# Attention on one core: three PSUM places for scores and units, one for results, and a new order at block and pair ends

## The chip, the cores and the metric

The kernel runs on all 8 cores of one Trainium2 chip, each with its own element of the batch; the cores don't talk to each other. The metric is the device time in microseconds of the slowest core, the median of several executions. A core has TensorE (PE in the profile; PEld is its weight load), VectorE (DVE), ScalarE (ACT), GpSimd (POOL) and SyncE (SP, which here only issues DMAs). Each works through its own instructions in order and waits at semaphores for the others.

## The reference

One transformer layer on x of [8, 2048, 1024]: attention with 16 heads of 64, then a feed-forward part whose inputs and weights are rounded in blocks of 16 to a 4-bit grid.

```python
x = x + attn(layernorm(x), Wq, bq, Wk, bk, Wv, bv, Wo, bo)   # rotary q, k; causal softmax
x = x + ffn(layernorm(x), w_gate, w_up, w_down)              # fp4_linear thrice, silu(gate) * up
def fp4_linear(x, w):
    return jnp.einsum('bsk,nk->bsn', fp4_quant_dequant(x), fp4_quant_dequant(w))
```

## The kernel before

A core handles 2048 tokens. Four stages follow each other. First, layernorm, transposes, the V projection of the first four pairs of heads and q and k of pair 0 (to about 100 us). Second, attention, pair of heads by pair of heads, eight of them (100 to 627 us). Third, the output product with the residual and the second layernorm's sums (to about 726 us). Fourth, the feed-forward part.

During attention VectorE also rounds the feed-forward weights ("chunks": 68 of 128 x 1024 numbers, six VectorE operations each: the maximum L300, a reciprocal L312, a product L317, two magic-number sums L330 and L335, and the output L340, with a small guard on GpSimd at L306 and an Abs on ScalarE at L322). The rounded chunks go through DMA transposes, to DRAM or straight to their place.

Attention of a pair runs over 40 steps: four query blocks of 512 (`qb` 0 to 3), and for each the key blocks `kc` of 128 up to the diagonal, 4, 8, 12 and 16 of them. A step is: scores of both heads (L933, with the causal mask by a second matmul at L940 on the four diagonal steps of a block), the exponential on ScalarE into a ring of six tiles PT (L959), and the products with V and with a matrix of ones, which gives the denominators (L977). Products follow their scores by two steps (`lag`). At the end of a block ScalarE copies the results and the denominators out of PSUM (`od_evict`, L993 and L996).

Between the steps of a pair stand units, groups of eight matmuls: at the eight steps named in `HALF` a quarter of q or of k of the next pair (`qk_half`, L689, copied out with the bias at L700), and in pairs 0 to 3 at the steps of `V_AT` a part of the V projection of the last four pairs (`v_proj`, L660, copied out at L668). When the last quarter of q or k is out, four DMAs swap its rows (`swap`) and three VectorE operations apply the rotation (`rope`, L731, L733, L734); the next pair's scores wait for it.

PSUM is four tiles PS[0] to PS[3] of 128 x 1024 floats, two banks each. Before the change PS[0] and PS[1] are places for scores and units in turn (`ring`), and PS[2] and PS[3] hold the results of blocks in turn (`od`). A place is asked for again two scores or units later, and then waits for the exponential or copy that empties it (`sc_free`).

The order of each engine is fixed when the program is built. TensorE's is that of the code. ScalarE's copies and Abs are tasks (`act_later`) that a small planner with estimated costs and clocks puts between the exponentials (`act_before`, `act_until`), or that are forced by name (`act_need`). VectorE's chunk operations are placed the same way (`dve_later`, `dve_until`, `dve_need`), and `w_max` paces the chunks by the step of attention.

The last pair (pair 7) has no units. At its step 2 it releases the loads of the output weights, and from step 8 on those of x (`last_pair`).

## Time and profile before

| | us |
|---|---|
| median of 3 executions (1259.91, 1262.16, 1290.05) | 1262.16 |
| profiled execution | 1270.63 |
| its span on core 4, the slowest | 1268.7 |
| spans of cores 0 to 3 | 1244.9, 1240.9, 1240.1, 1259.5 |
| spans of cores 4 to 7 | 1268.7, 1253.1, 1258.9, 1242.8 |
| busy on core 4: PE, DVE, ACT, POOL | 1075.4, 1010.6, 765.5, 142.0 |
| mean granted TensorE clock, core 4 and core 3 | 0.961, 0.966 |

The page of the profile has shares of the whole span, which average over stages with different limits. For a change in attention the view by stretch of time is of use, the windows: busy time of each engine in each stretch, the granted clock of TensorE as a share of 2.4 GHz, and the share of time that the 16 DMA engines are busy. The stretches are cut at the first exponential of pair 0, of pair 4 and of pair 7, at the last product, and at the first matmul of the feed-forward part. The view of waits adds up, for each pair of waiting line and releasing line, how long the engine stood still. In the timeline a row is a start, a duration, and in brackets the idle time ahead of it with what ended it.

### The profile page before, as it was taken

What the parts mean: (1) busy time and instruction counts of PE and PEld (TensorE: products, weight loads), DVE (VectorE), ACT (ScalarE), POOL (GpSimd) and SP (SyncE); (2) the same over time, 40 slices, a digit from 0 to 9 for tenths busy, and PEclk for the clock granted to TensorE, in tenths of its full rate; (3) what the DMA queues carried; (4) which work ended last, traced back from release to release, by engine and by line L of the source; (5) the groups of instructions that cost most, each with busy time, mean ns of one, the idle gap of its engine ahead of it and who ended that gap; (6) DMA issues with size and microseconds to landing.
All of it is one profiled execution on the core that took longest, in us unless ns stands there. A gap on an engine that the chain in (4) does not pass through costs nothing.

```text
span 1268.7 us, 18197 instructions; the slowest of 8 cores (1240.1 to 1268.7 us)
## 1 busy us (share of the span) xinstructions
PE 1075.4 (85%) x6112; PEld 451.4 (36%) x6112; DVE 1010.6 (80%) x1067; ACT 765.5 (60%) x1000; POOL 142.0 (11%) x229
## 2 busy tenths in 40 slices
PE   1898888988988788875799379999999999999996
PEld 0342223333322232221233135444444444444443
DVE  4597887678896989996874478889988888888875
ACT  3577878887887888886754454444444444444442
POOL 1001110111111020212310000000000000000000
PEclk9899999999998999997899679999999999999999
DMA  8947666757678584658899610000000000000000
GB/s 215 257 103 156 148 138 142 161 137 167 136 168 175 114 169 114 163 134 225 186 221 194 267 46 33 22 30 34 26 25 34 34 34 34 34 34 35 17 17 34
DMA packets 110747, 139.94 MB, mean 110 GB/s; under 512 B 77536, under 2 KB 81856, under 8 KB 109760
## 3 DMA queue, kind: packets, MB, share of 16 engines
q1 hardware_dynamic: 99248, 105.09, 32.8%
q0 software_dynamic: 9680, 27.40, 10.7%
q10 hardware_dynamic: 1728, 6.29, 1.7%
q8 instruction: 50, 0.82, 0.3%
q14 instruction: 41, 0.34, 0.1%
HBM read 96.29 MB, written 27.13 MB: 97 GB/s over the span
## 4 chain that ended last, share of the span: by engine, by line
DVE 32%; PE 23%; issue 16%; ACT 12%; DMA 12%; POOL 3%; SPq 1%; DVEq 1%; ACTq 0%; POOLq 0%
PE ps L689 5%; PE ps L977 5%; DVE h_u L317 4%; DVE h_u L1349 4%; DMA dn<-den 3%; PE ps L1318 3%; PE ps L933 3%; DVE sm_bm L300 3%; DVE h_u L330 3%; DVE h_y L335 3%; ACT h_y L322 2%; ACT PT L959 2%; PE ps L660 2%; DMA qx<-wd 2%; DVE qx L330 2%
## 5 line engine op out<-in xcount | busy, mean ns | idle before, releaser
L959 ACT ACTIVATE PT<-ps,nb 128x1024 bf16<-128x1024 f32 (+1 forms) x320 | 302.3, 992 | 13.3 <-PE ps L933 6.6
L322 ACT ACTIVATE h_y<-h_u 128x1024 f32<-128x1024 f32 (+1 forms) x48 | 47.3, 986 | 246.3 <-DVE h_u L317 246.3
L1318 PE MATMUL ps<-wgT,xqT 128*128 128x512 bf16 (+1 forms) x768 | 172.2, 368 | 6.3 <-ACT h_u L1340 4.7
L1318 PE MATMUL ps<-wuT,xqT 128*128 128x512 bf16 (+1 forms) x768 | 169.5, 364 | 0.0
L933 PE MATMUL ps<-qk 64*128 64x512 bf16 (+3 forms) x640 | 118.2, 361 | 59.2 <-ACT PT L959 34.4
L1362 PE MATMUL ps<-wdT,hqT 128*128 128x512 bf16 x704 | 161.1, 381 | 6.3 <-ACT hqT L1291 6.3
L689 PE MATMUL ps<-xlT,wqk 128*128 128x512 bf16 x512 | 128.8, 397 | 25.4 <-ACT PT L959 24.2
L977 PE MATMUL ps<-PT,vat 128*64 128x512 bf16 (+3 forms) x640 | 122.6, 380 | 1.6 <-ACT PT L959 1.2
L977 PE MATMUL ps<-PT,ones 128*64 128x512 bf16 (+3 forms) x640 | 115.4, 358 | 0.0
L1318 PEld LDWEIGHTS ps<-wuT,xqT 128*128 128x128 bf16 x768 | 75.9, 99 | 79.0 <-issue 3.7
L1318 PEld LDWEIGHTS ps<-wgT,xqT 128*128 128x128 bf16 x768 | 74.0, 99 | 78.2 <-issue 11.0
L330 DVE SCALAR_TENSOR_TENSOR qx<-qy,qx 128x1024 f32<-128x1024 f32 (+1 forms) x68 | 80.6, 1186 | 26.1 <-ACT qy L322 26.0
L933 PEld LDWEIGHTS ps<-qk 64*128 64x128 bf16 x640 | 35.4, 93 | 183.3 <-issue 182.2
L1362 PEld LDWEIGHTS ps<-wdT,hqT 128*128 128x128 bf16 x704 | 68.5, 98 | 86.4 <-issue 8.5
L306 POOL TENSOR_SCALAR qs_bmc<-qs_bm 128x64 f32<-128x64 f32 (+1 forms) x68 | 51.8, 761 | 384.8 <-DVE qs_bm L300 335.9
L306 POOL TENSOR_SCALAR sm_bmc<-sm_bm 128x64 f32<-128x64 f32 (+1 forms) x64 | 38.1, 595 | 505.2 <-DVE sm_bm L300 505.2
L340 DVE SCALAR_TENSOR_TENSOR qq<-qy,qs_bmc 128x1024 bf16<-128x1024 f32 (+1 forms) x68 | 80.1, 1179 | 14.4 <-DMA wgT<-qq 10.9
L300 DVE TENSOR_REDUCE qs_bm<-qx 128x64 f32<-128x1024 f32 (+1 forms) x68 | 80.1, 1178 | 12.5 <-DMA qx<-wd 7.5
L1143 PE MATMUL ps<-wo_b,vat 128*128 128x512 bf16 x256 | 64.4, 397 | 24.1 <-DVE x_t L1161 21.3
L322 ACT ACTIVATE qy<-qx 128x1024 f32<-128x1024 f32 (+1 forms) x68 | 70.5, 1037 | 23.6 <-DVE qx L317 23.4
L317 DVE TENSOR_TENSOR qx<-qx,qs_bm 128x1024 f32<-128x1024 f32 (+1 forms) x68 | 80.9, 1189 | 4.2
L335 DVE SCALAR_TENSOR_TENSOR qy<-qy,qx 128x1024 f32<-128x1024 f32 (+1 forms) x68 | 80.5, 1185 | 3.3
(91 smaller groups left out, 1511.3 us busy)
## 6 DMA issues: line engine op xcount, KB each, us to landing
qx<-wu SPq DMA_DIRECT2D x22, 512.0 KB, 3.7
qx<-wg SPq DMA_DIRECT2D x22, 512.0 KB, 4.3
x_a<-x SPq DMA_DIRECT2D x16, 512.0 KB, 17.1
qx<-wd SPq DMA_DIRECT2D x16, 512.0 KB, 5.2
x_t<-x POOLq DMA_DIRECT2D x16, 512.0 KB, 11.7
out<-x_t SPq DMA_DIRECT2D x16, 512.0 KB, 2.6
sw<-qk SPq DMA_DIRECT2D x56, 128.0 KB, 2.7
rb<-rscr POOLq DMA_DIRECT2D x28, 256.0 KB, 5.2
```

What stands on the lines that cost most here:

```text
L300: return dve((lambda v: v.tensor_reduce(sm[0][:, 0:F // 16], blk(u.ap(), F), AX.X, Alu.max, apply_absolute_value=True)), waits)
L306: return sch.add("gpsimd", (lambda g: g.tensor_scalar(sm[1][:, 0:nb], sm[0][:, 0:nb], 6e-12, 1.0 / UNIT, Alu.max, Alu.mult)), waits=[(sDVE ...
L317: return dve((lambda v: v.tensor_tensor(blk(u.ap(), F), blk(u.ap(), F), bc16(sm[0], F), Alu.mult)), [(sDVE, v3)])
L322: return act((lambda c: c.activation(y[:, 0:F], u[:, 0:F], AFT.Abs, scale=2.0 ** 22)), [(sDVE, v4)] + list(y_free))
L330: return dve((lambda v: v.scalar_tensor_tensor(u[:, 0:F], y[:, 0:F], MAGIC, u[:, 0:F], Alu.max, Alu.add)), [(sACT, a5)])
L335: return dve((lambda v: v.scalar_tensor_tensor(y[:, 0:F], y[:, 0:F], MAGIC, u[:, 0:F], Alu.max, Alu.subtract)), [(sDVE, v6)])
L689: ins = te.matmul(PS[k].ap()[:, 0:512], wqk[p % 2].ap()[:, kc, which * 128:which * 128 + 128], xlT.ap()[:, kc, tb * 512:(tb + 1) * 512], s ...
L933: ins = te.matmul(PS[k].ap()[:, 512 * h + o:512 * h + 512], q[r, 1, kc * 128:(kc + 1) * 128], q[r, 0, qb * 512 + o:(qb + 1) * 512], start= ...
L959: exp_a[n] = act((lambda c: c.activation(PT[j].ap()[:, :, o:512], sc[:, :, o:512], AFT.Exp, bias=nb12.ap(), scale=0.125)), ws, cost=0.31 + ...
L977: ins = te.matmul(od[64 * h:64 * h + 64, dst + o:dst + 512], lhs, PT[j].ap()[:, h, o:512], start=(kc == 0), stop=(kc == 4 * qb + 3), skip_ ...
L1318: ins = te.matmul(bank[:, 0:cn], xqT[t % 2].ap()[:, kc, :], w.ap()[:, n0:n1, kc, :], start=(kc == 0), stop=(kc == KC - 1))
L1362: ins = te.matmul(psO[:, nh * 512:(nh + 1) * 512], hqT[q % 2].ap()[:, jj, :], wdT.ap()[:, 4 * nh:4 * nh + 4, j, :], start=(j == 0), stop=( ...
```

## The change

The third place for scores and units is PS[2], from the start of attention on. PS[3] alone holds results. In a step the unit now stands ahead of the products, which are issued last. At the first step of a block the products of the block before are all issued right behind the scores (`products(1)`), and at the second step the copies of its results are forced into ScalarE's order ahead of the next exponential. At the end of a pair the two products that are left over are no longer issued there, but behind the first scores of the next pair. The units of q and k move to steps 2, 6, 10, 14, 18, 22, 26, 29 and those of V to 31, 33, 35, 37. The output product takes its first four banks as they are now named.

```diff
@@ -569,8 +569,9 @@
         a_evac = {}
         a_v = {}
         v_nm = {}
-        sc_free = [0, 0]
+        sc_free = [0, 0, 0]
         sc_n = [0]
+        n_ring = [2]
         tr_free = [0, 0]
 
         def load_xa(t):
@@ -639,10 +640,10 @@
             tr_free[k] = a_evac[t]
 
 
-        slot_task = [None, None]
+        slot_task = [None, None, None]
 
         def ring():
-            k = sc_n[0] % 2
+            k = sc_n[0] % n_ring[0]
             sc_n[0] += 1
             if slot_task[k] is not None:
                 act_need(slot_task[k])
@@ -807,6 +808,9 @@
             dve_until(sch.clock["tensor"])
         while act_tasks:
             act_until(1e9)
+
+        n_ring[0], sc_n[0] = 3, 0
+        sc_free[2] = max(tr_free)
         home["x"] = [(sACT, a_norm[NT - 1])]
         y_free.append(2)
 
@@ -909,12 +913,13 @@
 
 
         pt_free = {}
-        od_free = [0, 0]
+        od_free = [max(tr_free)]
+        od = PS[3].ap()
         den_read = []
         STEPS = [(qb, kc) for qb in range(4) for kc in range(4 * qb + 4)]
-        HALF = {1: (0, 0), 5: (0, 1), 8: (0, 2), 12: (0, 3),
-                15: (1, 0), 19: (1, 1), 22: (1, 2), 26: (1, 3)}
-        V_AT = {10: 0, 28: 1, 32: 2, 36: 3}
+        HALF = {2: (0, 0), 6: (0, 1), 10: (0, 2), 14: (0, 3),
+                18: (1, 0), 22: (1, 1), 26: (1, 2), 29: (1, 3)}
+        V_AT = {31: 0, 33: 1, 35: 2, 37: 3}
         n_step = [0]
         exp_a = {}
 
@@ -963,10 +968,8 @@
             return n
 
         def av(n, p, qb, kc):
-            k = (p * 4 + qb) % 2
             o = width(qb, kc)
             j = n % NPT
-            od = PS[2 + k].ap()
 
             def f(te):
                 ins = None
@@ -980,20 +983,19 @@
                             stop=(kc == 4 * qb + 3), skip_group_check=True)
                 return ins
             if kc == 0:
-                act_need(("od", p * 4 + qb - 2))
+                act_need(("od", p * 4 + qb - 1))
             pt_free[n] = pe(f, [(sACT, exp_a[n])]
-                            + ([(sACT, od_free[k])] if kc == 0 else []),
+                            + ([(sACT, od_free[0])] if kc == 0 else []),
                             cost=0.2 + 0.45 * (512 - o) / 512)
             if kc == 4 * qb + 3:
                 act_later(("od", p * 4 + qb), [(sPE, pt_free[n])],
-                          lambda: od_evict(p, qb, k, pt_free[n]))
-
-        def od_evict(p, qb, k, pp):
-            od = PS[2 + k].ap()
+                          lambda: od_evict(p, qb, pt_free[n]))
+
+        def od_evict(p, qb, pp):
             act((lambda c: c.copy(
                 attnT[:, p, qb * 512:(qb + 1) * 512], od[:, 0:512])),
                 [(sPE, pp)], cost=0.65)
-            od_free[k] = a = act((lambda c: c.copy(
+            od_free[0] = a = act((lambda c: c.copy(
                 den[:, qb * 512:(qb + 1) * 512], od[:, 512:1024])),
                 list(den_read), cost=0.65)
             if p == NP - 1:
@@ -1004,15 +1006,24 @@
 
         W_A, W_WO = len(w_out) + 2, 66
 
+        lag = []
+
+
+        def products(left):
+            while len(lag) > left:
+                av(*lag.pop(0))
+
         def whole_pair(p):
-            lag = []
             for s, (qb, kc) in enumerate(STEPS):
                 if p == 0 and kc == 0:
                     dve_need(("rope0", qb))
-                lag.append((scores(p, qb, kc), qb, kc))
-                if len(lag) > 2:
-                    n, b, c = lag.pop(0)
-                    av(n, p, b, c)
+
+
+                if kc == 1 and p * 4 + qb > 0:
+                    act_need(("od", p * 4 + qb - 1))
+                lag.append((scores(p, qb, kc), p, qb, kc))
+                if kc == 0:
+                    products(1)
                 if p < 4 and s in V_AT:
                     v_proj(4 * p + V_AT[s], 1)
                 if p + 1 < NP and s in HALF:
@@ -1027,10 +1038,11 @@
                     load_wqk(p + 2, [(sPE, qk_p[p])])
                 if p == NP - 1:
                     last_pair(s)
+                products(2)
                 w_max[0] = W_A + (W_WO - W_A) * (40 * p + s) // (40 * NP)
                 dve_until(max(sch.clock["tensor"], sch.clock["scalar"]))
-            for n, b, c in lag:
-                av(n, p, b, c)
+            if p == NP - 1:
+                products(0)
             if p == 0:
                 rope_v[0, 0] = rope_v[0, 1] = rope_tb[3]
             if p == 3:
@@ -1149,7 +1161,7 @@
                 return ins
             w = [(sWO, wo_ld[0]), (sDVE, last_v[t // 4])] + bo_w
             if i < 4:
-                w += [(sACT, sc_free[i])] if i < 2 else [(sACT, od_free[i - 2])]
+                w.append((sACT, sc_free[i] if i < 3 else od_free[0]))
             else:
                 w.append((sDVE, res1[bank_user(i)]))
             p_o[i] = pe(f, w, cost=4.1)
```

The order of TensorE at the end of a pair: these are its rows from the last scores of pair 1 to the first scores of pair 2, before the change. `qk1` is q and k of pair 1, `qk0` of pair 2; `ps0` to `ps3` are the four PSUM tiles.

```order
L933 MATMUL ps1<-qk1_81 128x128 x2
L940 MATMUL ps1<-mneg_44,idn_b_43 128x128 x2
L977 MATMUL ps3<-PT5_87,vat_74 64x384 x2
L977 MATMUL ps3<-PT5_87,ones64_45 64x384 x2
L977 MATMUL ps3<-PT0_82,vat_74 64x256 x2
L977 MATMUL ps3<-PT0_82,ones64_45 64x256 x2
L977 MATMUL ps3<-PT1_83,vat_74 64x128 x2
L977 MATMUL ps3<-PT1_83,ones64_45 64x128 x2
L933 MATMUL ps0<-qk0_80 128x512 x2
```

And the same place after it:

```order
L938 MATMUL ps1<-qk1_81 128x128 x2
L945 MATMUL ps1<-mneg_44,idn_b_43 128x128 x2
L980 MATMUL ps3<-PT5_87,vat_74 64x384 x2
L980 MATMUL ps3<-PT5_87,ones64_45 64x384 x2
L938 MATMUL ps2<-qk0_80 128x512 x2
L945 MATMUL ps2<-mneg_44,idn_b_43 128x128 x2
L980 MATMUL ps3<-PT0_82,vat_74 64x256 x2
L980 MATMUL ps3<-PT0_82,ones64_45 64x256 x2
L980 MATMUL ps3<-PT1_83,vat_74 64x128 x2
L980 MATMUL ps3<-PT1_83,ones64_45 64x128 x2
```

The first scores of pair 2 moved ahead of the last two steps' products of pair 1 and went from `ps0` to `ps2`.

TensorE around the second unit of pair 2, from the last product of its first block on, before the change (the place names tell who shares with whom):

```order
L977 MATMUL ps2<-PT5_87,vat_74 64x128 x2
L977 MATMUL ps2<-PT5_87,ones64_45 64x128 x2
L689 MATMUL ps1<-xlT_73,wqk1_79 128x512 x8
L933 MATMUL ps0<-qk0_80 128x512 x2
L977 MATMUL ps3<-PT0_82,vat_74 64x512 x2
L977 MATMUL ps3<-PT0_82,ones64_45 64x512 x2
L933 MATMUL ps1<-qk0_80 128x512 x2
```

And after it:

```order
L980 MATMUL ps3<-PT5_87,vat_74 64x128 x2
L980 MATMUL ps3<-PT5_87,ones64_45 64x128 x2
L938 MATMUL ps2<-qk0_80 128x512 x2
L938 MATMUL ps0<-qk0_80 128x512 x2
L690 MATMUL ps1<-xlT_73,wqk1_79 128x512 x8
L980 MATMUL ps3<-PT0_82,vat_74 64x512 x2
L980 MATMUL ps3<-PT0_82,ones64_45 64x512 x2
L938 MATMUL ps2<-qk0_80 128x512 x2
```

Two scores of the next block and the unit now stand between the last product of a block and the first of the next, and both products go to `ps3`.

ScalarE at the same block end, before the change (`PT0` and `PT1` are the first two steps of the new block; L993 and L996 are the copies of results, L700 that of the unit):

```order
L959 ACTIVATE PT0_82<-ps1,nb12_49 128x1024
L959 ACTIVATE PT1_83<-ps0,nb12_49 128x1024
L993 CAST vat_74<-ps2 128x512
L996 COPY den_103<-ps2 128x512
L700 ACTIVATE qk1_81<-ps1,bqks_48 128x512
L959 ACTIVATE PT2_84<-ps0,nb12_49 128x1024
```

And after it:

```order
L964 ACTIVATE PT0_82<-ps1,nb12_49 128x1024
L995 CAST vat_74<-ps3 128x512
L998 COPY den_103<-ps3 128x512
L964 ACTIVATE PT1_83<-ps2,nb12_49 128x1024
L964 ACTIVATE PT2_84<-ps0,nb12_49 128x1024
L701 ACTIVATE qk1_81<-ps1,bqks_48 128x512
L964 ACTIVATE PT3_85<-ps2,nb12_49 128x1024
```

The copies of results moved ahead of the second exponential of the block, and the unit's copy moved behind its third.

## Rows read from the trace of the kernel before

**Rows 1.** Windows, core 4: stretch; span, busy per engine (count), clock, DMA share, GB/s.
```profile
core 4: us, PE busy (x) PEld busy (x) DVE busy (x) ACT busy (x) POOL busy (x), PEclk, DMA share, GB/s
99.90:374.70 274.80, 242.07 (x1488) 83.74 (x1488) 219.98 (x220) 218.33 (x270) 35.81 (x54) 0.98 0.67 150
374.70:567.00 192.30, 158.76 (x1009) 54.09 (x1008) 168.35 (x160) 158.78 (x193) 29.43 (x43) 0.96 0.67 146
567.00:627.10 60.10, 41.38 (x264) 12.23 (x264) 42.17 (x46) 45.10 (x53) 17.88 (x28) 0.80 0.85 198
627.10:726.20 99.10, 73.39 (x297) 26.55 (x298) 57.32 (x79) 42.96 (x72) 11.38 (x22) 0.88 0.93 235
```

**Rows 2.** Waits of PE, 99.9 to 567 us: us in total, times, longest.
```profile
PE ps L689 <- ACT PT L959: 24.2, 24, 2.0
PE ps L933 <- ACT PT L959: 16.7, 20, 2.1
PE ps L933 <- ACT qk L700: 14.7, 16, 3.2
PE ps L933 <- DVE qk L734: 3.4, 3, 1.3
```

**Rows 3.** Waits of PE in pairs 4 to 6 alone, 374.7 to 567 us.
```profile
PE ps L933 <- ACT PT L959: 11.0, 12, 2.1
```

**Rows 4.** Waits of ACT, 99.9 to 567 us.
```profile
ACT qk L700 <- PE ps L689: 40.1, 33, 2.9
ACT vat L668 <- PE ps L662: 20.4, 15, 2.0
ACT qy L322 <- DVE qx L317: 11.3, 10, 2.9
```

**Rows 5.** Waits of DVE, 99.9 to 567 us.
```profile
DVE qs_bm L312 <- POOL qs_bmc L306: 36.3, 47, 6.7
DVE qx L330 <- ACT qy L322: 25.6, 14, 4.5
```

**Rows 6.** Timeline of PE, last unit of pair 4 to first unit of pair 5.
```profile
420.38 1.89 PE L689 MATMUL ps<-xlT,wqk 128*128 128x512 bf16 x8
...
426.06 0.39 PE L933 MATMUL ps<-qk 64*128 64x512 bf16 x2
...
427.06 0.39 PE L933 MATMUL ps<-qk 64*128 64x512 bf16 x2
...
440.72 0.39 PE L933 MATMUL ps<-qk 64*128 64x512 bf16 x2 [1.20 <-DVE qk L734]
...
442.69 3.38 PE L689 MATMUL ps<-xlT,wqk 128*128 128x512 bf16 x8 [0.87 <-ACT PT L959]
```

**Rows 7.** Timeline of SP and DVE: swap and end of the rotation of pair 5.
```profile
425.67 2.52 SPq L272 DMA_DIRECT2D sw<-qk  x4
...
439.35 1.23 DVE L734 TENSOR_TENSOR qk<-qk,sw 128x2048 bf16<-128x2048 bf16 x1
```

**Rows 8.** Groups by line and shape, ACT, 99.9 to 627.1 us: busy, mean ns, idle before.
```profile
L959 ACT ACTIVATE PT<-ps,nb 128x1024 bf16<-128x1024 f32 x224 | 239.3, 1123 | 7.9 <-PE ps L933 6.6 <-PE ps L940 1.1
L996 ACT COPY den<-ps 128x512 f32<-128x512 f32 x31 | 18.6, 601 | 2.4 <-DMA dn<-den 2.2
L993 ACT CAST vat<-ps 128x512 bf16<-128x512 f32 x31 | 18.1, 585 | 3.8 <-PE ps L977 3.8
```

**Rows 9.** Windows, core 3: pairs 0 to 3, pairs 4 to 6, output product.
```profile
99.40:385.00 285.60, 246.75 (x1488) 84.63 (x1488) 219.98 (x219) 218.09 (x271) 35.80 (x54) 0.96 0.69 144
385.00:576.20 191.20, 157.65 (x1008) 53.89 (x1008) 168.26 (x160) 158.71 (x193) 28.98 (x43) 0.97 0.66 146
...
635.00:715.40 80.40, 71.17 (x296) 26.11 (x296) 55.97 (x78) 42.90 (x72) 12.36 (x22) 0.98 1.00 286
```

**Rows 10.** Timeline of DVE and of ACT in pair 7.
```profile
595.38 1.23 DVE L340 SCALAR_TENSOR_TENSOR qq<-qy,qs_bmc 128x1024 bf16<-128x1024 f32 x1 [10.87 <-DMA wgT<-qq]
...
598.26 1.06 ACT L322 ACTIVATE qy<-qx 128x1024 f32<-128x1024 f32 x1 [9.49 <-DVE qx L317]
```

## The prediction

> **What bounds the kernel now.** I read the stretches of core 4, the slowest, first. The seven pairs of heads that carry units (pairs 0 to 6) take 274.8 + 192.3 = 467.1 us, the eighth 60.1, the output product 99.1 [rows 1]. In pairs 0 to 3 TensorE is busy for 242.07 of 274.8 us, VectorE for 219.98 and ScalarE for 218.33; in pairs 4 to 6 it is 158.76, 168.35 and 158.78 of 192.3. So three engines stand at 80 to 88% at once and none is full: the stretch is bound by waits of one for another, and the next view is who waits for whom. TensorE waits in pairs 0 to 6 are four kinds [rows 2]: a unit (eight matmuls of the next pair's q or k) waits for an exponential, 24.2 us in 24 places; scores wait for an exponential, 16.7; scores wait for the copy of a unit, 14.7; the first scores of a pair wait for the rotation on VectorE, 3.4 in three places. In the mirror, ScalarE waits 40.1 + 20.4 us for units to end [rows 4]. Both come of two places shared by scores and units: a unit takes one, so only one score stands ahead of ScalarE. VectorE's own waits are 36.3 us for GpSimd's guard of its scales and 25.6 us for ScalarE's Abs, which stands in ScalarE's order behind exponentials and copies [rows 5].
>
> **What the change removes.** No instruction is added or dropped; places and order change. With three places a unit waits for the exponential of two scores back, no longer one back, and ScalarE holds two exponentials, at a mean 1.12 us each [rows 8], against 1.89 us of unit [rows 6]. So the 24.2 us go, and so do the 14.7, since the place of a unit's results is asked for three scores later, one more than now. Of the 16.7 us of scores waiting for an exponential, 11.0 lie in pairs 4 to 6 [rows 3], where ScalarE has as much work as TensorE; I leave these. The other 5.7 in pairs 0 to 3, where TensorE has 24 us more work than ScalarE, I take as gone. TensorE's account: 24.2 + 14.7 + 5.7 = 44.6 us.
>
> **What it adds: a shorter cover of the rotation.** The last unit of a pair moves from step 26 to step 29. Now, in pair 4, it ends at 422.3; its rows are swapped by four DMAs from 425.67 on and VectorE ends the rotation at 440.6 [rows 6, 7], 18.3 us later, behind quantizer work that stands ahead of it. The first scores waited 1.20 us for it [rows 6]. Three steps of 1.00 us (426.06 to 427.06) leave the cover, and the last two products, which now run ahead of those scores, run behind them; the two narrow ones take about 0.7 us, my estimate from the 0.39 us of a full pair of matmuls. So each of these waits grows by 3.7, to about 5 us: in three places 11 us, from nothing now to be hidden behind. What stands behind the waiting scores on TensorE are the two products and the unit of step 2; ScalarE is without exponentials meanwhile. In pairs 0 to 3 the four V units follow at steps 31, 33, 35 and 37; ten steps and four units of 1.89 us or more are 17.6 us at least, against the 18.3, so I take 0, with 0.7 a pair as the other end. A DMA is not added: swaps, loads and stores are the same, and the swaps are issued in the same place of SP's queue.
>
> **One place for results.** The copies of a block's two halves take 585 and 601 ns [rows 8] and now stand on ScalarE right behind the first exponential of the next block. The first product of that block waits for them. What covers them: the scores of steps 1 and 2 and the unit of step 2, since every block of pairs 0 to 6 has a unit at its third step. Unit and copies start at nearly the same time and 1.89 is more than 1.19, so I cost it at 0. Without the cover it would be 1.12 + 1.19 us less the two narrower scores, 0.7, or 1.6 us, at 31 block ends 50 us. Pair 7 has no units, but there ScalarE sets the pace (45.10 us busy against 41.38), goes on to the next exponentials behind the copies, and three scores stand ready: 0.
>
> A rule of the Trainium skill speaks against this part: the page "Perfetto Trace Analysis", section "Matmuls" under "Optimizing Tensor Performance", asks that independent groups of matmuls rotate through different PSUM banks so that the evacuation of one overlaps the next group. Results lose that rotation here. No row of before shows one place of results; by the rule the 50 us of the last paragraph would be paid, by my reading of the cover none.
>
> **The sum.** TensorE's account is 44.6 - 11 = 33.6 us. VectorE allows less: of its 467.1 us 388.3 are busy and 36.3 are the guard, both unchanged, as its order keeps the same operations (325 rows between the second rotation of pair 1 and that of pair 7, before and now). If every Abs wait went, it would gain 25.6, and no more. I take 22 on core 4, leaving a seventh of these waits. Core 3 has the same VectorE work but 285.6 + 191.2 = 476.8 us [rows 9]; it is 9.7 behind core 4 with a lower granted clock in pairs 0 to 3 (0.96 for 0.98). Where VectorE sets the pace such a loss of TensorE's is mostly covered, so I count 22 + 5 = 27 there.
>
> Pair 7 and the output product I count at 0. In pair 7 VectorE stands 10.87 us behind a DMA transpose and ScalarE 9.5 behind VectorE [rows 10]; the DMA engines are 0.85 and 0.93 busy there [rows 1], and all of this work is released by the start of pair 7, so it moves as a block. The output product is 99.1 us on core 4 but 80.4 on core 3 [rows 1, 9]: the profiled run, 1270.6 us (span 1268.7 and 1.9 around it), is 8.4 above the median of 1262.2 by that stretch of one core. Core 3's span is 1259.5, near the median, so the gain of core 3 is the one to take off: 1262.2 - 27 = 1235.
>
> **The rivals.** (1) TensorE is freed and VectorE's waits for GpSimd shrink as well, since a guard is issued earlier against an operation that is no longer late; then TensorE's 33.6 holds and core 3 gains its 9.7 besides: 1262.2 - 43 = 1219. For it: GpSimd's longest wait was 6.7 us, far above its own operation. Against: the order of VectorE, which puts the reciprocal close behind the guard, is as before. (2) The gain is eaten by the mutual waits: ScalarE works strictly in order and already waits 11.3 us for VectorE's multiply [rows 4] while VectorE waits 25.6 for Abs. With less slack both grow; and after a wait of 5 us at a pair's start TensorE may fall to its lower clock, as it did behind 442.69, where a unit took 3.38 us after short waits instead of 1.89 [rows 6]. If half of the Abs waits stay and three such starts cost 1.5 us each, the gain is 12.8 - 4.5 = 8: 1254. (3) Slower: the one place of results is not covered. It decides from 27/31 = 0.9 us per block end; the whole 1.6 us would give 1235 + 50 = 1285. For it: copies stand behind an exponential that may itself be late. Against: the unit at step 2, everywhere but in pair 7. (4) The output stretch absorbs the gain, as its loads are no earlier: I put this into (2), with the same price, since the loads are released by pair 7's start.
>
> **Chances.** My forecast 0.52, with 1226 to 1245 as its own range; (1) 0.15; (2) with (4) 0.27; (3) 0.06. Over 2%, about what a measurement of this kernel can tell from no change, is under 1236.9: that is just over half of my forecast (0.28) and all of (1), 0.43. Slower by over 2% is over 1287.4; nearly all of (3) lies around there, 0.05. The rest, 0.52, is within 2%. The range reaches from (1) to a little beyond (2), 1219 to 1256; it leaves out (3) and the outer edges of (1) and (2), some 0.18.
>
> **What would show it.** In the profile after: the unit's wait for an exponential and the scores' wait for a unit's copy near 0 (now 24.2 and 14.7); pairs 0 to 3 near 64.5 us each (now 274.8/4 = 68.7) and pairs 4 to 6 near 62.3 (now 64.1), together 445; the first scores of pairs 5, 6 and 7 waiting some 5 us each for the rotation; VectorE some 87% busy in pairs 0 to 6 (388.3 of 445, now 83%) with Abs waits under 10 us; no wait of products for the copies of results over 0.3 us a block. I am wrong if the waits of rows 2 go but VectorE's waits grow by as much, or if products wait at the block ends, or if the output stretch lengthens by what attention gained.

## The result, and the profile after

The changed kernel takes 1258.8 us (median of 20 runs, 1262.1 before); the ratio is 0.9943, 95% interval 0.9917 to 0.9969. By the ratio that is a gain of 7 us where 27 were forecast, and the median is beyond the upper end of my range, 1256 (by the ratio it would be 1255). Ratios leave out executions in which one die ran disturbed and medians don't, so gains below are taken from ratios, as shares of 1262 us.

The profiled run takes 1253.2 us (1270.6 before). Core 4 is the slowest again. Its stretches, in the columns of [rows 1]: pairs 0 to 2, pair 3, pairs 4 to 6, pair 7, output product (windows of the changed kernel):

```profile
100.20:290.70 190.50, 175.16 (x1104) 60.90 (x1106) 159.32 (x163) 162.12 (x202) 24.06 (x37) 0.98 0.70 158
290.70:376.10 85.40, 62.12 (x376) 20.88 (x374) 59.04 (x57) 54.58 (x67) 12.51 (x17) 0.86 0.68 135
376.10:574.00 197.90, 158.89 (x1010) 54.02 (x1008) 169.24 (x163) 158.07 (x191) 33.34 (x45) 0.90 0.71 141
574.00:633.00 59.00, 42.90 (x276) 13.03 (x274) 45.76 (x49) 46.13 (x54) 15.62 (x28) 0.78 0.91 211
633.00:706.10 73.10, 69.48 (x297) 25.84 (x298) 52.45 (x74) 42.84 (x72) 10.49 (x20) 1.00 1.02 288
```

Pairs 0 to 2 take 63.5 us each, better than the forecast 64.5. Pair 3 alone takes 85.4, and 4 to 6 take 197.9 where I had 187 and the kernel before 192.3 [rows 1]. The two views of waits for pairs 0 to 6 say why; they answer rows 2 and 4 (TensorE first, then ScalarE: total us, times, longest).

```profile
PE ps L980 <- ACT den L998: 22.7, 3, 16.4
PE ps L938 <- DVE qk L735: 16.2, 4, 6.5
PE ps L980 <- ACT PT L964: 15.3, 14, 2.6
PE ps L690 <- ACT PT L964: 10.7, 25, 1.4
PE ps L938 <- ACT PT L964: 10.1, 17, 1.0
```

```profile
ACT den L998 <- DMA dn<-den: 27.5, 4, 18.8
...
ACT qk L701 <- PE ps L690: 15.2, 13, 2.4
```

The largest wait is new: products (L980) wait 22.7 us in three places for the second copy of results (L998, the denominators), and that copy waits 27.5 us for a transfer. Pair 3 shows it in order of time (timelines of ScalarE, TensorE and SyncE; the columns are start, duration, instruction, idle before it):

```profile
298.02 1.10 ACT L964 ACTIVATE PT<-ps,nb 128x1024 bf16<-128x1024 f32 x1
299.02 0.58 ACT L995 CAST vat<-ps 128x512 bf16<-128x512 f32 x1
318.38 0.58 ACT L998 COPY den<-ps 128x512 f32<-128x512 f32 x1 [18.78 <-DMA dn<-den]
```

```profile
299.27 3.46 PE L690 MATMUL ps<-xlT,wqk 128*128 128x512 bf16 x8 [0.16 <-ACT PT L964]
319.11 0.64 PE L980 MATMUL ps<-PT,vat 128*64 128x512 bf16 x2 [16.38 <-ACT den L998]
```

```profile
296.57 1.21 SPq L272 DMA_DIRECT2D dn<-den  x2
```

The first copy of block 0 runs at 299.0. The second must not overwrite denominators that the gather of pair 2 (`dn<-den`) has yet to read. It waits until 318.4 and holds the exponentials behind it on ScalarE and, since there is one place for results, block 1's products on TensorE. The gather is two transfers of 8 KB, one for each head, issued from 296.6 on; they landed 16.6 and 21.1 us after their issue. In the kernel before the same copy waited 0.23 us in pair 3 (timelines of ScalarE and SyncE, the kernel before):

```profile
315.51 0.58 ACT L993 CAST vat<-ps 128x512 bf16<-128x512 f32 x1
316.31 0.59 ACT L996 COPY den<-ps 128x512 f32<-128x512 f32 x1 [0.23 <-DMA dn<-den]
```

```profile
308.41 1.16 SPq L272 DMA_DIRECT2D dn<-den  x2
```

It was close there too: 7.7 us from the issue to the moment when the copy could start (308.41 to 316.08), and the second half landed 7.8 after it. The change shortened the first in every pair; the second grew in pairs 3 and 5 and fell in 2 and 4. The table has both, as means of eight cores from the instructions of the two traces; pair starts are first exponentials, and a landing is that of the later half, counted from the issue of the first.

| pair | 2 | 3 | 4 | 5 |
|---|---|---|---|---|
| gather issued after the pair's start, before / after | 0.2 / 2.1 | 1.7 / 5.3 | 0.7 / 2.1 | 1.6 / 2.2 |
| from issue until block 0's copy could start, before / after | 7.8 / 4.4 | 7.4 / 3.1 | 8.4 / 5.9 | 8.2 / 5.9 |
| from issue to landing, before / after | 8.7 / 3.8 | 8.6 / 15.1 | 7.9 / 6.2 | 2.5 / 7.4 |
| wait of the copy, before / after | 1.4 / 0.1 | 1.3 / 12.0 | 0.4 / 0.4 | 0.0 / 1.6 |

The time of a run is that of its slowest core, and the stall is unequal: pair 3 takes 73 to 76 us on five cores and 83 to 85 on cores 2, 4 and 7. Over the eight cores the mean span fell from 1251.1 to 1235.9 us, by 15.2, twice the 7 us that the runs gained. Over the executions that the ratios count, the slowest core stood 11.0 us above the mean of the eight before (38 of them) and 15.8 after (15).

### The profile page after: what moved, and what is told of

It reads as the page before. It is cut to its first block, busy times and chain, and to the rows that moved or that the text cites. A ratio compares the mean times of both kernels' runs of the same rounds, so it can differ in the third digit from the quotient of the medians.

```text
span 1251.1 us, 18204 instructions; the slowest of 8 cores (1225.1 to 1251.1 us)
## 1 busy us (share of the span) xinstructions
PE 1071.2 (86%) x6112; PEld 450.1 (36%) x6112; DVE 1008.2 (81%) x1067; ACT 764.1 (61%) x1000; POOL 143.4 (11%) x229
## 4 chain that ended last, share of the span: by engine, by line
DVE 30%; PE 29%; issue 15%; ACT 12%; DMA 9%; POOL 2%; SPq 1%; DVEq 1%; ACTq 0%; POOLq 0%
PE ps L1330 6%; PE ps L980 5%; PE ps L690 4%; DMA dn<-den 4%; PE ps L1155 4%; DVE h_u L317 4%; DVE h_u L1361 3%; PE ps L938 3%; ACT PT L964 3%; DVE sm_bm L300 3%; DVE h_y L335 3%; DVE h_u L330 3%; ACT h_y L322 2%; DMA qx<-wd 2%; PE ps L1374 2%
## 5 line engine op out<-in xcount | busy, mean ns | idle before, releaser
L980 PE MATMUL ps<-PT,vat 128*64 128x512 bf16 (+3 forms) x640 | 123.7, 385 | 54.5 <-ACT den L998 28.1
L690 PE MATMUL ps<-xlT,wqk 128*128 128x512 bf16 x512 | 129.5, 399 | 11.6 <-ACT PT L964 10.7
L938 PE MATMUL ps<-qk 64*128 64x512 bf16 (+3 forms) x640 | 115.7, 369 | 27.3 <-DVE qk L735 16.2
L980 PE MATMUL ps<-PT,ones 128*64 128x512 bf16 (+3 forms) x640 | 116.7, 366 | 0.0
L1330 PEld LDWEIGHTS ps<-wuT,xqT 128*128 128x128 bf16 x768 | 75.9, 99 | 79.7 <-issue 5.0
L1374 PEld LDWEIGHTS ps<-wdT,hqT 128*128 128x128 bf16 x704 | 68.6, 99 | 87.0 <-issue 9.3
L300 DVE TENSOR_REDUCE qs_bm<-qx 128x64 f32<-128x1024 f32 (+1 forms) x68 | 80.0, 1179 | 17.5 <-DMA qx<-wd 10.7
L980 PEld LDWEIGHTS ps<-PT,vat 128*64 128x64 bf16 x640 | 37.5, 109 | 127.8 <-issue 119.7
L938 PEld LDWEIGHTS ps<-qk 64*128 64x128 bf16 x640 | 30.0, 94 | 142.8 <-issue 139.9
## 6 DMA issues: line engine op xcount, KB each, us to landing
x_a<-x SPq DMA_DIRECT2D x16, 512.0 KB, 16.2
```

The lines of the kernel that those rows point to most:

```text
L300: return dve((lambda v: v.tensor_reduce(sm[0][:, 0:F // 16], blk(u.ap(), F), AX.X, Alu.max, apply_absolute_value=True)), waits)
L690: ins = te.matmul(PS[k].ap()[:, 0:512], wqk[p % 2].ap()[:, kc, which * 128:which * 128 + 128], xlT.ap()[:, kc, tb * 512:(tb + 1) * 512], s ...
L938: ins = te.matmul(PS[k].ap()[:, 512 * h + o:512 * h + 512], q[r, 1, kc * 128:(kc + 1) * 128], q[r, 0, qb * 512 + o:(qb + 1) * 512], start= ...
L980: ins = te.matmul(od[64 * h:64 * h + 64, dst + o:dst + 512], lhs, PT[j].ap()[:, h, o:512], start=(kc == 0), stop=(kc == 4 * qb + 3), skip_ ...
L1330: ins = te.matmul(bank[:, 0:cn], xqT[t % 2].ap()[:, kc, :], w.ap()[:, n0:n1, kc, :], start=(kc == 0), stop=(kc == KC - 1))
L1374: ins = te.matmul(psO[:, nh * 512:(nh + 1) * 512], hqT[q % 2].ap()[:, jj, :], wdT.ap()[:, 4 * nh:4 * nh + 4, j, :], start=(j == 0), stop=( ...
```

## The experiments

All are set against the kernel before on the same chip. The table gives the ratio with its interval and, from the traces, the mean over eight cores of the time of each pair and of the seven together.

| kernel | what it is | median us, ratio (interval) | pairs 0 to 6 | sum |
|---|---|---|---|---|
| before |  | 1262.1 | 70.7 70.1 67.6 69.0 64.5 61.6 64.0 | 467.6 |
| changed |  | 1258.8, 0.9943 (0.9917 to 0.9969) | 63.0 65.8 60.5 77.9 62.6 64.2 64.9 | 458.9 |
| late | changed, big transfers at steps 8, 18 | 1246.2, 0.9884 (0.9827 to 0.9942) | 62.2 65.9 67.9 70.2 62.3 61.7 64.8 | 455.0 |
| soon | changed, big transfers at steps 3, 5 | 1253.6, 0.9933 (0.9907 to 0.9959) | 62.3 66.0 63.0 74.7 64.3 63.0 64.9 | 458.1 |
| wo_moved | changed, output weights not in pair 3 | 1281.0, 0.9979 (0.9909 to 1.0049) | 62.4 65.8 60.6 72.4 62.8 64.6 64.7 | 453.4 |
| wqk_moved | changed, q and k weights later in pair 3 | 1248.6, 0.9884 (0.9837 to 0.9932) | 62.9 66.2 60.3 72.4 63.2 63.9 64.9 | 453.8 |
| den5 | changed, second place for block 0's denominators | 1242.4, 0.9858 (0.9799 to 0.9917) | 62.4 63.4 60.7 70.5 63.8 59.5 61.8 | 442.2 |
| half26 | changed, last unit at step 26 | 1251.3, 0.9892 (0.9810 to 0.9973) | 62.8 67.7 68.0 65.9 63.6 59.0 62.6 | 449.7 |
| den5_half | den5 and half26 | 1227.2, 0.9746 (0.9717 to 0.9776) | 62.2 64.0 62.0 65.7 58.2 58.4 57.9 | 428.2 |
| res2 | new order, two and two places | 1306.6, 1.0340 (1.0274 to 1.0407) | 75.4 73.9 73.6 77.2 72.2 70.9 75.6 | 518.9 |
| ring2 | new order, two and one place | 1311.0, 1.0406 (1.0345 to 1.0467) | 75.9 73.6 73.7 78.0 72.6 70.1 76.2 | 520.0 |
| old_order | old order, three and one place | 1249.3, 0.9904 (0.9870 to 0.9937) | 66.1 66.4 69.9 68.6 67.2 59.8 59.5 | 457.4 |
| old_den5 | old_order and den5 | 1239.9, 0.9820 (0.9760 to 0.9881) | 65.8 65.4 67.2 68.3 59.8 62.0 60.4 | 448.9 |
| before_den5 | before, and den5 | 1262.3, 0.9954 (0.9913 to 0.9995) | 71.3 66.9 66.9 74.8 61.8 63.7 63.8 | 469.3 |
| den5_half_drain | den5_half, pairs drained | 1232.2, 0.9739 (0.9647 to 0.9830) | 63.0 64.9 62.7 66.2 56.5 58.8 62.7 | 434.7 |
| den5_half_wo | den5_half and wo_moved | 1227.7, 0.9713 (0.9657 to 0.9768) | 62.4 64.3 61.8 64.9 58.3 59.0 58.1 | 428.8 |

### Is it the denominators' wait? den5 and its control

```diff
+    den1 = at("den1", OFF_D + 53248, [128, 512], F32)
...
-                den[:, qb * 512:(qb + 1) * 512], od[:, 512:1024])),
-                list(den_read), cost=0.65)
+                den1[:] if p % 2 and qb == 0 else
+                den[:, qb * 512:(qb + 1) * 512], od[:, 512:1024])),
+                list(den_old if qb == 0 else den_read), cost=0.65)
...
```

> The changed kernel, with a second place for the denominators of block 0 (pairs by turns), so that this copy waits for a gather of two pairs ago; blocks 1 to 3 keep their place and their wait. The gather of a pair with the second place goes out in two pieces for each half. Theory A: the wait at block 0 goes; block 1's copies come about 19 us after the pair's start, so where the gather lands 10 us late (cores 0, 1, 3, 5, 6) pair 3 falls from 74 to 64 us, and on cores 2, 4, 7, where it landed 22 to 27 us after the pair's start, a wait of 3 to 8 us stays there: pair 3 at 68 to 72; the time falls by 8 to 14 us, to 1245 to 1251. Rival B (the crowded transfers hold up other work as well): pair 3 stays above 72 us on all cores, the time within 4 us of 1258.8.

Measured: 1242.4 us; the ratio is 0.9858 for 0.9943, some 11 us under the changed kernel. Pair 3 falls to 66.7 to 68.4 us on five cores; 73.4, 76.6 and 77.6 remain on cores 0, 4 and 7. On core 4 block 1's copy still waits 6.3 us for the gather:

```profile
  ACT den L1004: 6.3, 1
...
DMA to landing us min/median/max: 16.3/18.2/20.1
```

(The tile `dn` of den5, 290 to 318 us: the wait for its landing, and the landing.) The gather is as late as in the changed kernel, so it is the wait that cost the time, not the crowd of transfers by itself. Theory A holds, and the gain is the one that it named; pair 3 stays some 3 to 6 us above what it named. The gain is not in pair 3 alone: pairs 5 and 6 also lose 4.7 and 3.1 us, and VectorE's wait for Abs in the seven pairs falls to 12.7 us, where it was 26.6 before and 22.6 in the changed kernel (means of eight).

> Control: the kernel before with the second place for block 0's denominators. In its profiled run the copies of the denominators waited for the gather 2 to 5 us in pairs 1 and 2. Theory A (the wait cost the old kernel little and became dear only where block ends come sooner and nothing else is slack): 1257 to 1262 us, ratio 0.995 to 1.0. Rival B (the wait was an old loss that the change only made visible): 1245 to 1252, as much as the 16 us that it brings to the changed kernel.

The same edit in the kernel before. Measured: 1262.3, ratio 0.9954, which theory A allows; the interval reaches from 1 to 11 us of gain, so the times alone don't set it apart from den5's 11. The traces do. Its copies no longer wait, and still the seven pairs take 1.7 us more (pair 1 takes 3.2 less, pair 3 takes 5.8 more, why is open) and the mean span is 1251.4 us for 1251.1; den5 takes 16.7 us off the seven pairs and 12.4 off the mean span. The wait was cheap in the old kernel and became dear by the change.

### Why the gather lands late: late, soon, wo_moved, wqk_moved

```diff
-                if s == 2 and 2 <= p < 6:
+                if s == 18 and 2 <= p < 6:
...
-                if p + 2 < NP and s == 0:
+                if p + 2 < NP and s == 8:
```

> The changed kernel, with the two big transfers at the head of a pair issued later: the query-key weights of the pair after next at step 8 instead of 0, the copy of the output weights at step 18 instead of 2. Theory A (the denominators' copy of block 0 waits for the gather dn<-den of the pair before, which crawls behind these transfers in pair 3): the gather lands 2 to 5 us after its issue in pair 3 (before: 11 to 21 us on core 4), the copies' wait for it goes from 18.8 us to under 2, pair 3 takes 62 to 66 us on every core instead of 73 to 85, and the time falls by 10 to 18 us, to 1241 to 1249 us. Rival B (the transfers are merely crowded, and whatever comes at steps 8 to 25 waits instead, the swap or the broadcast of the reciprocals): pair 3 stays above 70 us and the time is within 5 us of the changed kernel's 1258.8.

Measured: each half of the gather lands 1.9 to 2.1 us after its issue on every core, in pairs 1 to 5; the timelines of ScalarE and SyncE of late, core 4, pair 3:

```profile
304.85 0.64 ACT L995 CAST vat<-ps 128x512 bf16<-128x512 f32 x1
305.32 0.66 ACT L998 COPY den<-ps 128x512 f32<-128x512 f32 x1
```

```profile
301.73 1.16 SPq L272 DMA_DIRECT2D dn<-den  x2
```

The wait is gone, pair 3 falls by 7.7 us. Pair 2 rises by 7.4: there the loads of the quantizer's rows come late, by 8.7 us on core 4. So A is right on the cause of the wait and B on its sequel: the sum of the pairs gains only 3.9. The time gains some 7 us on the changed kernel (0.9884 for 0.9943, the intervals just overlap), less than A said; more than the sum of the pairs, since the spread is smaller, pair 3 now at 67 to 75 us over the cores.

What was on its way with the gather in pair 3 of core 4, changed kernel first, then late (issues: size, median us to landing; `stg<-qq` and `wuT_d<-stg` are a transpose and a store of the quantizer, which go out on SyncE's queue just ahead of the gather in both):

```profile
wqk<-wqk POOLq DMA_DIRECT2D x1, 512.0 KB, 20.1
wo_d<-wo POOLq DMA_DIRECT2D x1, 512.0 KB, 22.7
wuT_d<-stg SPq DMA_DIRECT2D x1, 256.0 KB, 22.0
dn<-den SPq DMA_DIRECT2D x2, 8.0 KB, 18.9
stg<-qq SPq DMA_TRANSPOSE x1, 20.1
```

```profile
wuT_d<-stg SPq DMA_DIRECT2D x1, 256.0 KB, 2.3
dn<-den SPq DMA_DIRECT2D x2, 8.0 KB, 2.0
stg<-qq SPq DMA_TRANSPOSE x1, 3.1
```

All five are slow together, and on every core the gather's second half lands 0.3 to 1.0 us after the store that stands ahead of it on its own queue, in the changed kernel and in late. So the place behind the store is not slow by itself; whether the two big transfers reach the gather directly or by way of that store no run separates, since none moved the store.

Then less of it, `soon`:

```diff
-                if s == 2 and 2 <= p < 6:
+                if s == 5 and 2 <= p < 6:
...
-                if p + 2 < NP and s == 0:
+                if p + 2 < NP and s == 3:
```

> The changed kernel, with the two big transfers of a pair's head moved by a few steps only: weights at step 3 instead of 0, output weights at step 5 instead of 2, so that the gather of the denominators is issued ahead of them and everything else stays. Theory A (the gather must go first, nothing else): it lands 2 to 5 us after its issue in pairs 2 to 5, the denominators' copies wait under 1 us, pair 2 stays at 60 to 62 us (with the transfers at steps 8 and 18 it was 65 to 72), pair 3 is 62 to 67, time 1238 to 1246. Rival B (the transfers slow whatever shares their time): the gather lands quickly, but pair 2 or 3 takes 68 us and more through the weight rows or the broadcast, time 1246 to 1254.

Measured: 1253.6, ratio 0.9933 for 0.9943, no gain that can be told; the gather lands after 12.2 us (mean of eight, pair 3), and pair 3 takes 74.7. But the edit doesn't do there what it was made for. In pair 3 the gather itself comes late, and the weights still go out 1.7 us ahead of it on every core; only the output weights now follow it, by 2.0 us (core 4, timelines of GpSimd and SyncE):

```profile
292.08 0.59 POOL L272 DMA_DIRECT2D wqk<-wqk  x1
```

```profile
293.82 1.17 SPq L272 DMA_DIRECT2D dn<-den  x2
```

So theory A is not tested in pair 3. Of pairs 2 to 5 the gather is ahead of both in pair 5 alone, of the weights by 0.4 us, and there it lands after 6.0 to 7.7 us, where A had 2 to 5: so short a lead doesn't save it. Whether a longer one would, with the transfers still at the pair's head, stays open. Which of the transfers it is was tried in pair 3 alone, wo_moved first:

```diff
-                if s == 2 and 2 <= p < 6:
-                    j = p - 2
+                if s == 2 and p in (2, 4, 5, 6):
+                    j = {2: 0, 4: 1, 5: 2, 6: 3}[p]
```

> The changed kernel, with the copy of a quarter of the output weights taken out of pair 3 alone (pairs 2, 4, 5, 6 instead of 2 to 5). Theory A (that copy, reading and writing device memory, is what slows the gather of pair 3): the gather lands 3 to 6 us after its issue in pair 3, the denominators' copies wait under 3 us, pair 3 takes 62 to 66 us instead of 73 to 85, time 1243 to 1250. Rival B (the weights of the pair after next alone do it): the gather still lands 8 us late and more, pair 3 stays at 72 and above.

```diff
-                if p + 2 < NP and s == 0:
+                if p + 2 < NP and s == (8 if p == 3 else 0):
```

> The changed kernel, with the load of the query-key weights issued at step 8 instead of 0 in pair 3 alone. Theory B (that load, just ahead of the gather, is what slows it): the gather lands 3 to 6 us after its issue in pair 3, pair 3 takes 62 to 66 us, time 1243 to 1250. Theory A (the copy of the output weights does it): the gather still lands 8 us late and more, pair 3 at 72 and above. If each kernel gets about half of it, neither does it alone and it is their sum.

Measured: landing after 9.5 and 8.6 us for 15.1, pair 3 at 72.4 and 72.4 for 77.9. Each by itself takes about 6 of the 15; it is their sum, as the last expectation allowed. In time wqk_moved gains some 7 us on the changed kernel (0.9884, the intervals overlap) and wo_moved none that can be told (0.9979), though its seven pairs are as short. What stays open is why these same transfers, issued in both kernels at a pair's head, took 9 to 20 us (the weights, pair 3) after the change and 6 to 9 before. Counted from each core's own start, the eight issue them within some 6 us of each other after the change and 12 before. Another difference: the quantizer's transpose goes out 0.2 us ahead of the weights after the change and takes 10 to 20 us; before, it goes 1.6 us ahead and takes 3.7 to 4.8. In den5_half, where it goes 2.5 us ahead and lands after 3 to 4, the weights take 5.3 to 8.3. Whether either is the reason no run shows.

### The rotation: half26, and both together

```diff
-        HALF = {2: (0, 0), 6: (0, 1), 10: (0, 2), 14: (0, 3),
-                18: (1, 0), 22: (1, 1), 26: (1, 2), 29: (1, 3)}
+        HALF = {2: (0, 0), 5: (0, 1), 9: (0, 2), 12: (0, 3),
+                16: (1, 0), 19: (1, 1), 23: (1, 2), 26: (1, 3)}
```

> The changed kernel with the units of the next pair's queries and keys at steps 2, 5, 9, 12, 16, 19, 23, 26 instead of 2 to 29: the last one three steps earlier, as in the kernel before. Theory C (the rotation of the next pair's keys ends too late by those three steps): the first scores' wait for it, 5 to 6.5 us at the start of pairs 5, 6 and 7, falls below 2 us, pairs 4 to 6 take 58 to 61 us instead of 62 to 65, the granted clock in pairs 4 to 6 rises from 0.85 to 0.94 towards 0.95, and the time falls by 8 to 12 us to 1247 to 1251. Rival D (VectorE's own order sets it: the rotation starts 8 us after its swapped halves have landed, behind pieces of weight quantization): the waits fall by under 2 us each and the time by under 4 us.

Measured: the waits for the rotation fall from 15.4 to 3.9 us (mean of eight, pairs 0 to 6) and pairs 5 and 6 to 59.0 and 62.6. Theory C holds for the wait and for the granted clock (0.95 in pairs 4 to 6 for 0.91, means of eight); of the three pairs only pair 5 falls as far as it said. But the time gains some 6 us (0.9892 for 0.9943), not clear of the noise: the gathers of pairs 1 and 2 now land after 8.1 and 7.6 us, the copies wait 4.5 and 3.3, and these pairs take 67.7 and 68.0. The stall has moved, which speaks for removing the wait and not for steering around it.

Then both, den5's edit and this one, in den5_half:

> The second place for block 0's denominators (by itself 1242.4 us) together with the earlier units (by themselves 1251.3 us; their pairs 5 and 6 took 58 to 60 and 62 us, but pairs 1 and 2 65 to 73 with 8 us of waits for the gather). Theory A (two separate losses, the copy's wait and the late rotation): both gains add where they do not overlap, pairs 1 and 2 back at 62 to 65 and 61, pairs 4 to 6 at 58 to 63, 1236 to 1242 us. Rival B (one budget of transfers: what one saves the other meets a few us later): 1243 to 1252.

Measured: 1227.2, with den5_half_wo the fastest of all kernels here. By the ratios the two repairs gain some 11 and 6 us on the changed kernel, and together 25, at least their sum; that it is more is not clear of the noise. Stretches on core 4, pairs 0 to 3, 4 to 6, output product, and TensorE's waits from 99.7 to 527 us (line numbers are up to 6 higher in this kernel: L986 is L980):

```profile
99.90:357.20 257.30, 234.91 (x1476) 81.98 (x1478) 218.71 (x220) 217.46 (x271) 38.87 (x54) 0.97 0.74 160
357.20:531.10 173.90, 153.73 (x1012) 52.76 (x1010) 157.07 (x152) 155.14 (x190) 30.51 (x42) 0.96 0.68 151
587.00:676.50 89.50, 76.03 (x298) 27.05 (x298) 67.92 (x91) 43.80 (x73) 12.97 (x24) 0.90 0.96 274
```

```profile
PE ps L986 <- ACT PT L970: 19.9, 24, 2.3
PE ps L691 <- ACT PT L970: 10.0, 16, 1.4
PE ps L944 <- ACT PT L970: 8.0, 11, 2.5
PE ps L944 <- DVE qk L736: 2.3, 2, 1.2
```

No product waits for a copy, and the granted clock in pairs 4 to 6 is 0.96, where it was 0.90 in the changed kernel. The stretch of the output product is longer, 92.1 us for 75.7 (means of eight), with the DMA engines busy throughout (0.96 on core 4): attention ends 34 us earlier than in the changed kernel, the feed-forward part begins only 18 earlier.

To that, in den5_half_wo, wo_moved's edit was added:

> The kernel of 1227.2 us, with the copy of a quarter of the output weights moved out of pair 3, the most crowded one (pairs 2, 4, 5, 6 instead of 2, 3, 4, 5). Theory A (pair 3 takes 3 to 4 us more than its neighbours because three big streams share the transfers there): pair 3 from 64 to 68 down to 61 to 64, pair 6 up by 0 to 2, 1222 to 1227 us. Rival B (the loss moves on to pair 6, or the gained time is given back in the output stage, where the transfers are busy throughout): 1226 to 1231.

Measured: 1227.7. Pair 3 loses 0.8 us only and nothing is won. Rival B, and a miss of mine.

### Places and order apart: res2, ring2, old_order, old_den5

res2 has the new order with the old places:

```diff
-        n_ring[0], sc_n[0] = 3, 0
+        n_ring[0], sc_n[0] = 2, 0
...
+            k = (p * 4 + qb) % 2
...
+            od = PS[2 + k].ap()
```

> The changed order of products, units and copies, with the places of before: two for scores and units, two for results. It tells whether the one place for results makes the stall of pair 3. Theory A1 (the one place: products of block 1 wait for the copy that waits for the gather): with two places the products go on, pair 3 falls to 64 to 67 us on all cores, pairs 0 to 2 lose some of their gain (units and scores wait for exponentials again, 3 to 4 us a pair), and the time is 1245 to 1255. Theory A2 (ScalarE works in order: the exponentials stand behind the waiting copy whatever the places): the copies still wait 8 to 18 us in pair 3, it stays at 73 to 85 us, and with pairs 0 to 2 at 66 to 68 the time is 1262 to 1275.

Measured: 1306.6 us, every pair 7 to 13 us slower than in the changed kernel, pair 3 excepted. Neither A1 nor A2 had that. The copies wait 0.1 us in pair 3, so the question it was made for stays unanswered; it answers another. TensorE's waits, core 4:

```profile
PE ps L690 <- ACT PT L963: 64.4, 56, 2.5
PE ps L937 <- ACT PT L963: 20.5, 30, 1.9
PE ps L937 <- DVE qk L735: 17.3, 3, 7.7
```

All 56 units wait for an exponential, 1.15 us each. In the new order a unit comes ahead of the products; with two places it needs the one that the exponential of the last scores still reads, and no product fills the time. The third place is what makes this order possible.

ring2 has one place for results and the third place left empty:

```diff
-        n_ring[0], sc_n[0] = 3, 0
+        n_ring[0], sc_n[0] = 2, 0
```

> The changed kernel with the third place for scores and units left empty: two places for scores and units, one for results, new order. Against the same order with two places for results (1306 us) it gives the price of the one place for results by itself. Theory A (the unit and the held-back step at a block's end cover the two copies, as the prediction had it): 1303 to 1312 us, with products waiting for copies under 0.3 us a block. Rival B (not covered: 1 to 1.6 us at each of 31 block ends): 1335 to 1355 us.

Measured: 1311.0, and 520.0 us for seven pairs against 518.9. The one place for results, by itself, costs 1.1 us in 28 blocks, and TensorE's view of waits has no product that waits for a copy. Theory A. The ratios stand further apart, 1.0406 and 1.0340, but their intervals overlap.

old_order has the new places with the order and unit steps of before:

```diff
...
+                products(2)
-                if kc == 0:
-                    products(1)
...
-                products(2)
-            if p == NP - 1:
-                products(0)
+            products(0)
```

> The places of the change (three for scores and units, one for results) with the order of before: products two steps behind the scores and ahead of the unit, units at the old steps, the pair drained at its end. With the new order on the old places, which took 1306 us, it completes a square of two by two. Theory A (places and order need each other: three places make units ahead of products possible, and only the new block end covers the copies out of the one place): first products of a block wait for the copies about 1.2 us at 31 block ends, 37 us, against the 15 us or so that scores and units no longer wait: 1275 to 1290 us. Rival B (the places do it all, the order little): pairs 0 to 2 at 61 to 66 us as in the changed kernel, 1245 to 1260.

Measured: 1249.3, ratio 0.9904, not slower but as fast as the changed kernel or faster (the intervals overlap). TensorE's waits, core 4:

```profile
PE ps L980 <- ACT den L998: 43.5, 21, 3.5
PE ps L980 <- ACT PT L964: 7.8, 12, 1.0
PE ps L938 <- DVE qk L735: 2.4, 2, 1.7
```

The uncovered copies are there, 43.5 us in 21 places, just as A said; but waits of units and scores for exponentials and copies, 55.6 us before [rows 2], are down to 0.6. By the times B is nearer.

old_den5 is this with den5's edit:

> The places of the change with the order and the unit steps of before (by themselves 1249.3 us), and the second place for block 0's denominators. It tells what the new order is worth once the two losses of the changed kernel are gone (new order, earlier units, second place: 1227.2). Theory A (the order pays, by covering the copies at block ends, which in the old order cost TensorE 42 us of waits in seven pairs, 21 of 2 us): 1238 to 1248 us, so the new order is worth 10 to 20. Rival B (the places and the denominators do it all): 1224 to 1232.

Measured: 1239.9, ratio 0.9820; den5_half, with the new order and the earlier units, is 9 us faster by the ratios (12.7 by the medians). The intervals touch, so this is nearer to theory A than to B and not more.

### Scores that run on: den5_half_drain

```diff
-            if p == NP - 1:
-                products(0)
+            products(0)
```

> The kernel of 1227.2 us (second place for block 0's denominators, earlier units), with the products of a pair all issued before the next pair's first scores, which undoes the running over of the scores. Theory A (running over covers the last block's copies and the last exponentials: about 2 to 3 us at 7 pair ends): 1240 to 1248 us. Rival B (the next pair's first scores wait for the rotation anyway, so nothing is covered): 1226 to 1232.

Measured: 1232.2, ratio 0.9739 against 0.9746. The seven pairs are 6.5 us slower, but the stretch of the output product is 6.6 shorter (85.5 us for 92.1, means of eight), and no difference in time can be told. The time is at the edge of rival B's, the slower pairs are what A had: inconclusive.

## Why the prediction was wrong, step by step

- **"One place for results: 0", the step that failed.** I asked what covers the two copies and found the unit of step 2. That part holds: ring2 against res2 gives 1.1 us in seven pairs, and in den5_half no product waits for a copy. I did not ask what the second copy itself waits for. It waits for the gather; rows 8 had it, 2.2 of 2.4 us idle `<-DMA dn<-den`, in a row that I read for its duration. A wait that only ScalarE paid before, 5.6 us in seven pairs (mean of eight), is passed on to TensorE by the one place: some 12 of 14.4 us (mean of eight; 22.7 on core 4), for a forecast of 0. With the wait taken away (den5) the gain is 18 us by the ratio and the time 1242.4, in the range of my forecast. So this step is some 11 of the 20 us that were missing.
- **VectorE's 22 us of Abs waits: not gained.** The sum took this term, not TensorE's. The waits went from 25.6 to 25.0 us on core 4 (26.6 to 22.6 over eight cores); with the denominators' wait gone they are 12.7.
- **"A DMA is not added", right and not enough.** The queue keeps its order, but the gather left 1.4 to 3.6 us later after the start of pairs 2 to 4 and block 0's end came earlier. Between issue and need there were 7.4 to 8.4 us there and are now 3.1 to 5.9. That could be had from the order of the rows and from the trace of before. That the landing itself would grow from 8.6 to 15.1 us in pair 3 could not.
- **What the change removes: too large.** The scores' wait for a unit's copy is gone (14.7 to nothing shown), the unit's fell from 24.2 to 10.7, not to 0, and a kind that I had not foreseen appears: products wait 15.3 us for exponentials. Scores for exponentials are 10.1; I had left 11.0. So 55.6 became 36.1, less 19.5 for a forecast 44.6.
- **Cover of the rotation: right.** 16.2 us in four places, longest 6.5; forecast about 5 each in three places, 11 more than 3.4.
- **VectorE's cap: not a cap.** With the denominators' wait gone, seven pairs fall from 467.6 to 442.2 us (means), near the forecast 445. With the late rotation gone too they fall to 428.2. VectorE's busy time in them is 375.8 us on core 4, for 388.3 before [rows 1]: some of the quantizer's work slid behind attention, and what has to end with the pairs is less than I counted.
- **Pair 7 and output product: 0, about right here.** Pair 7 is 59.0 for 60.1 on core 4 (56.6 for 59.7 over eight); from the end of attention to the feed-forward's first product it is 75.7 us for 81.0 (means). Rival (4) shows only where attention gains more: in den5_half attention ends 45.7 us earlier than before (means), the feed-forward begins 34.6 earlier.
- **The rivals.** The result lies nearest to (2), but not by its mechanism: VectorE waits 25.0 us for Abs, as before [rows 5], and not more. Its lower clock is seen: 0.90 for 0.96 in pairs 4 to 6, and 0.86 in the pair that stalls (behind 442.69, the row that the rival named, it was 0.55 from 442.7 to 446.1 us); what it cost no run separates from the waits. The cause is (3)'s place with another reason: the results place was not covered, against one transfer and in one or two pairs, not at 31 block ends.

The rule of the Trainium skill that I weighed ("Perfetto Trace Analysis", "Optimizing Tensor Performance", "Matmuls": independent groups should rotate through PSUM banks) is borne out where the order gives no cover, at 43.5 us in old_order; with the new order the one place cost 1.1 us (ring2 against res2), until the copy had a wait of its own.

## What to carry to other kernels

Before a buffer loses its second place, list every wait of the instruction that frees it, and for a wait on a transfer set the time from its issue to its need against its landing, at the slowest core. Test the parts of such a change as a square (places by order): here the places brought the gain, the order alone cost 3.4%, and both together needed two further repairs. Where a stall moves when something else is moved, remove the wait, not its occasion.

## What was not expected of the hardware

A gather of twice 8 KB, issued on one queue 1.1 to 2.0 us behind two transfers of 512 KB on another, landed after 11 to 22 us in pair 3 of the changed kernel, and after 2.5 in late, where these came 13 us and more behind it. Issued 0.4 us ahead of the first of them it still took 6.0 to 7.7 (soon, pair 5). In that stretch of the changed kernel the DMA engines of core 4 were 1.06 busy at 127 GB/s (windows of the changed kernel, 294 to 314 us; the view counts a packet whole where it starts, so a share can pass 1), where the output product had 1.02 at 288: a high busy share does not say that much is moved.

```profile
294.00:314.00 20.00, 6.13 (x34) 1.91 (x30) 8.61 (x9) 3.58 (x6) 2.17 (x4) 0.71 1.06 127
```
